# Mixture of values with the softmax weights stationary, scaled by token, in a one-core decoder layer

## The chip, the cores and the metric

The kernel runs on one core of a Trainium2 chip. The metric is device time in microseconds (us), the median of several runs of one program. Five engines work side by side and meet only at semaphores: TensorE (PE, with its weight loads shown apart as PEld), VectorE (DVE), ScalarE (ACT), GpSimd (POOL) and the DMA queue of SyncE (SP).

## The reference, cut to what matters

One pre-norm decoder layer over 128 sequences of 64 tokens, width 128, 16 heads of 8: self attention (rotated, with a decay and a causal mask), cross attention to a context, and a gated MLP. Both attentions end in the same way:

```python
attn = jax.nn.softmax(scores, axis=-1)
out = jnp.einsum('bhqk,bhkd->bhqd', attn, v)
out = jnp.transpose(out, (0, 2, 1, 3)).reshape(b, n, d)
return out @ Wo.T          # cross: concat @ W_o.T + b_o
```

## The kernel before, in words

Two sequences (128 tokens, called a pair) are one work item; there are 64. Every engine runs its own list of calls in `step`, once for each of 72 steps; `at(n)` is the pair that is n steps behind. So a step of TensorE works on pair t of the self attention's input (`at(0)`), pair t-2 of its scores and mixture, t-4 and t-5 of the cross attention and t-7 of the MLP. An engine takes its list strictly in order, so a call that waits holds up all behind it.

`A` is the self attention's state, `B` the cross attention's. Each owns two PSUM banks (`s.scores`), which hold in turn the scores (for the maximum), the transposed scores with the maximum subtracted (`scoresT_first`, `scoresT_rest`), the mixture, and the projection; the next pair's `scores` waits for `x_updated`, which `add_residual` (L757) gives when it has read the projection. A third bank (`s.lin`) holds the inputs turned, then q, k, v, then the turned slots.

`exponent` (L542) writes the unnormalised weights to `s.probs` with keys on the partitions: for each of 8 head pairs a block of 128 columns, the queries of both sequences; the 128 partitions are the 64 keys of two heads. Then, all in fp32:

- `sum_weights` (L936): 8 products. A 128x32 block of constants is stationary, 128 columns of `probs` move, and the four head pairs of a round land on four groups of 32 PSUM partitions. The result is the sum for each query, already repeated for each of a head's 8 rows.
- `mix` (L947): 16 products, with 128x32 of `s.values` stationary and 64 columns of `probs` moving, again on four groups of 32 output partitions.
- `invert` (L746) takes the reciprocal of 128x128 sums on VectorE, while `mix` still runs; `scale_mixed` (L751) multiplies. The result `mixedT` is already transposed, with head and channel on the partitions, as `project` (L960) needs it.

`take_values` (L501) fills `s.values`, four copies on ScalarE for each attention and pair. `mm` (L807) is the helper through which nearly all products go, so they all stand at L808 in the profile and are told apart by their operands; `pe.transpose` calls stand at their own lines (L814, L830, L831, L862).

Of the kernel before, what the change touches and what calls it, by code (L numbers as in the profile page):

```python
# [7 lines left out]
F32 = mybir.dt.float32  # L8
# [39 lines left out]
def constants():  # L48
# [10 lines left out]
    ones = np.zeros((2, SEQ, 2, 4, DH), np.float32)  # L59
    for h2 in range(2):  # L60
        for i in range(2):
            ones[h2, :, i, 2 * i + h2] = 1
    freq = np.float32(np.pi) ** (np.float32(1) - np.arange(0, DH, 2, dtype=np.float32) / np.float32(DH))
    def packed(dt, *parts):
# [9 lines left out]
        "c_float": packed(F32, k[:, None] * freq[None, :], k[:, None], ones.reshape(128, 2 * 4 * DH)),  # L74
# [8 lines left out]
def build(nc, a, out):  # L83
# [4 lines left out]
    with ExitStack() as ctx:  # L88
# [9 lines left out]
        c_float = sb("c_float", [128, DH // 2 + 1 + 2 * 4 * DH])  # L98
        angle, kpos = c_float[:, 0:DH // 2], c_float[:, DH // 2:DH // 2 + 1]
        ones = c_float[:, DH // 2 + 1:].rearrange("p (i m) -> p i m", i=2)  # L100
# [75 lines left out]
        def attention_state(n, bank, score_bank):  # L176
# [9 lines left out]
            s.values = sb(f"{n}_values", [128, 2, 8, 4, 2 * DH])  # L186
# [4 lines left out]
            s.inv_sum = sb(f"{n}_inv_sum", [128, TOK])  # L191
# [21 lines left out]
            s.sums_ready = sem(f"{n}_sums_ready")  # L213
            s.inv_sum_ready = sem(f"{n}_inv_sum_ready")
            s.mixedT_ready = sem(f"{n}_mixedT_ready")
# [69 lines left out]

        def slot_block(s, u, a):
            return s.slots[:, u, a * BLOCK:a * BLOCK + HEADS * SLOT]
# [14 lines left out]
        def _(sp):  # L302
# [54 lines left out]
        def _(pool):  # L357
# [4 lines left out]
            pool.wait_ge(self_values_cleared, 1)  # L362
            pool.memset(A.key_diag[:].bitcast(F32), 0.0).then_inc(self_cleared, 1)
            pool.memset(B.shift[:], 0.0)
            pool.memset(B.values[:], 0.0).then_inc(cross_slots_cleared, 1)
            pool.wait_ge(cross_slots_cleared, 1)
# [100 lines left out]
        def _(act):  # L467
# [33 lines left out]
            def take_values(s, p):  # L501
# [4 lines left out]
                v = s.lin[:, 2 * D:3 * D].rearrange("p (j i t d) -> p j i t d", i=2, t=2, d=DH)  # L506
# [63 lines left out]
            def step(at):  # L570

                self_high(at(1))
                turn_ffn_in(at(7))
# [483 lines left out]
```

## Time and profile before

| | us |
|---|---|
| median of 3 runs | 713.37 |
| the three runs | 712.72, 713.37, 721.03 |
| the profiled execution | 712.84 |
| its span, first to last instruction | 711.1 |

| engine | busy us | share of the span | instructions |
|---|---|---|---|
| TensorE, products | 659.0 | 93% | 18370 |
| TensorE, weight loads | 547.4 | 77% | 18370 |
| VectorE | 576.8 | 81% | 1464 |
| ScalarE | 564.9 | 79% | 1351 |
| GpSimd | 512.4 | 72% | 983 |

The mean granted clock of TensorE is 0.978 of 2.4 GHz. Busy times of TensorE are modelled ends of overlapping products, so what a group of products costs is read from the start of one group to the start of the next, not from its length.

### The profile page before, as it was taken

The page shows a single profiled execution, that of the slowest core. Times are in us where ns is not written, and L with a number is a line of the kernel's source. Part 1 is how long each engine was busy: PE and PEld are TensorE (multiplying, and loading weights), DVE is VectorE, ACT ScalarE, POOL GpSimd, SP SyncE. Part 2 cuts the span into 40 slices and gives each one's busy share as a digit, 9 for nine tenths or more (in the row PEclk, how much of TensorE's full clock was granted, in tenths as well). Part 3 has the DMA queues.
Part 4 walks back from the last instruction along what each step waited for, and adds up shares of the span by engine and source line. Part 5 has one row for each costly group of instructions (what it writes and reads, how often), then busy time and mean ns, then how long its engine had stood idle before and what let it go on. Part 6 is the DMA issues. An engine that isn't in the chain of part 4 may idle for free.

```text
span 711.1 us, 43576 instructions
## 1 busy us (share of the span) xinstructions
PE 659.0 (93%) x18370; PEld 547.4 (77%) x18370; DVE 576.8 (81%) x1464; ACT 564.9 (79%) x1351; POOL 512.4 (72%) x983
## 2 busy tenths in 40 slices
PE   1678999999999999999999999999999999999863
PEld 0467888887888888888788888888888888888752
DVE  6447888888888888888888888888888888888742
ACT  4358888888888888988898889888888888888641
POOL 5346778777777777777777777778777777777642
PEclk9999999999999999999999999999999999999965
DMA  5433122222222222222222222222222222222100
GB/s 157 117 86 83 34 47 47 44 39 43 48 38 44 43 49 42 37 44 48 42 39 44 48 41 42 42 48 45 45 36 46 48 42 38 42 47 46 30 17 12
DMA packets 167762, 34.33 MB, mean 48 GB/s; under 512 B 142096, under 2 KB 167056, under 8 KB 167568
## 3 DMA queue, kind: packets, MB, share of 16 engines
q1 hardware_dynamic: 167136, 31.34, 22.3%
q8 instruction: 146, 2.39, 1.5%
q14 instruction: 48, 0.39, 0.2%
q10 hardware_dynamic: 432, 0.21, 0.1%
HBM read 10.53 MB, written 4.19 MB: 21 GB/s over the span
## 4 chain that ended last, share of the span: by engine, by line
PE 78%; ACT 5%; DMA 4%; SPq 4%; issue 3%; DVE 2%; POOL 2%; POOLq 0%; DVEq 0%; ACTq 0%
PE psum L808 66%; PE psum L862 7%; PE psum L814 3%; SPq L332 3%; DMA self_key_diag<-self_stacked 2%; DMA cross_key_diag<-cross_stacked 1%; ACT cross_probs L544 1%; ACT cross_values L509 1%; PE psum L830 1%; DMA w_int<-in_w_int 1%; PE psum L831 1%; ACT cross_stacked L552 1%; ACT cross_slots L497 1%; ACT self_slots L497 1%; POOL rstd L375 1%
## 5 line engine op out<-in xcount | busy, mean ns | idle before, releaser
L743 DVE TENSOR_REDUCE cross_max_wide<-psum 128x16 f32<-128x1024 f32 x64 | 78.4, 1225 | 36.3 <-PE psum L808 36.3
L397 POOL TENSOR_TENSOR self_slots<-rot,self_slots 128x256 f16<-128x256 f32 x64 | 43.2, 675 | 52.0 <-ACT self_slots L497 52.0
L743 DVE TENSOR_REDUCE self_max_wide<-psum 128x16 f32<-128x1024 f32 x64 | 78.2, 1222 | 2.5 <-PE psum L808 0.7
L552 ACT ACTIVATE self_stacked<-psum 128x1024 f16<-128x1024 f16 x64 | 65.5, 1023 | 17.0 <-PE psum L862 17.0
L544 ACT ACTIVATE cross_probs<-psum 128x1024 f32<-128x1024 f32 x64 | 65.5, 1024 | 5.0 <-PE psum L808 3.4
L544 ACT ACTIVATE self_probs<-psum 128x1024 f32<-128x1024 f32 x64 | 65.5, 1024 | 1.6 <-PE psum L808 1.4
L446 POOL TENSOR_TENSOR ffn_hidden<-ffn_hidden 128x384 f16<-128x384 f32 x64 | 58.5, 914 | 10.1 <-ACT ffn_hidden L568 10.1
L375 POOL TENSOR_TENSOR rstd<-var_eps,minus_half 128x3 f32<-128x3 f32 x70 | 61.6, 880 | 5.5
L552 ACT ACTIVATE cross_stacked<-psum 128x1024 f16<-128x1024 f16 x64 | 65.2, 1018 | 0.0
L748 DVE RECIPROCAL self_inv_sum<-psum 128x128 f32<-128x128 f32 x64 | 61.3, 957 | 4.7 <-PE psum L808 4.7
L385 POOL TENSOR_TENSOR rot<-rot_a,rot_b 128x256 f32<-128x256 f32 x64 | 46.5, 727 | 24.3 <-DVE rot_b L726 17.6
L748 DVE RECIPROCAL cross_inv_sum<-psum 128x128 f32<-128x128 f32 x64 | 60.7, 948 | 2.0 <-PE psum L808 2.0
L808 PE MATMUL psum<-self_stacked,self_key_diag 128*128 128x64 f16 x1024 | 52.9, 196 | 8.0 <-DVE self_max_wide L743 6.1
L539 ACT ACTIVATE cross_shift<-psum 64x64 bf16<-64x64 f32 x64 | 13.9, 217 | 55.0 <-PE psum L808 55.0
L509 ACT ACTIVATE self_values<-psum 64x64 f32<-64x64 f32 x256 | 55.4, 216 | 2.2
L808 PE MATMUL psum<-ffn_inputT,w_in 128*128 128x128 f16 x768 | 55.9, 224 | 1.0 <-ACT ffn_inputT L491 1.0
L808 PE MATMUL psum<-w_both,cross_inputsT 128*128 128x128 f32 (+1 forms) x256 | 56.7, 344 | 0.0
L509 ACT ACTIVATE cross_values<-psum 64x64 f32<-64x64 f32 x256 | 54.9, 214 | 2.2
L808 PEld LDWEIGHTS psum<-self_stacked,self_key_diag 128*128 128x128 f16 x1024 | 43.4, 99 | 16.6 <-DVE self_max_wide L743 7.5
L808 PEld LDWEIGHTS psum<-ffn_inputT,w_in 128*128 128x128 f16 x768 | 44.6, 100 | 14.0 <-issue 12.3
L808 PE MATMUL psum<-cross_stacked,cross_key_diag 128*128 128x64 f16 x1024 | 51.5, 194 | 1.8 <-DMA cross_key_diag<-cross_stacked 1.2
L441 POOL TENSOR_TENSOR cross_slots<-cross_qk,cross_slots 128x256 f16<-128x256 f32 x64 | 43.0, 672 | 14.1 <-ACT cross_slots L497 9.3
(131 smaller groups left out, 2017.9 us busy)
## 6 DMA issues: line engine op xcount, KB each, us to landing
self_key_diag<-self_stacked SPq DMA_DIRECT2D x256, 32.0 KB, 2.3
cross_key_diag<-cross_stacked SPq DMA_DIRECT2D x256, 32.0 KB, 2.0
context<-in_ctx SPq DMA_DIRECT2D x64, 64.0 KB, 2.9
out_x<-x_all SPq DMA_DIRECT2D x64, 64.0 KB, 3.0
x_all<-in_x SPq DMA_DIRECT2D x3, 896.0 KB, 5.5
x_all<-in_x SPq DMA_DIRECT2D x1, 832.0 KB, 5.0
w_int<-in_w_int SPq DMA_DIRECT2D x1, 576.0 KB, 6.4
w_both<-in_w_both SPq DMA_DIRECT2D x2, 256.0 KB, 4.3
```

What stands on the lines that cost most here:

```text
L375: pool.tensor_tensor(rstd[:, t.u], var_eps[:], minus_half[:].broadcast_to([128, 3]), ALU.pow).then_inc(rstd_ready, 1)
L385: pool.tensor_tensor(rot[:].rearrange("p a h d -> p (a h d)"), rot_a[:].rearrange("p a b -> p (a b)"), rot_b[:].rearrange("p a b -> p (a b ...
L397: pool.tensor_tensor(low_slots(A, p.u)[:, :, :, 0:DH], rot[:], high_slots(A, p.u)[:, :, :, 0:DH], ALU.subtract).then_inc(A.low_ready, 1)
L441: pool.tensor_tensor(low_slots(B, p.u)[:, :, :, 0:DH], cross_qk[:], high_slots(B, p.u)[:, :, :, 0:DH], ALU.subtract).then_inc(B.low_ready, 1)
L446: pool.tensor_tensor(F.hidden16[:, 1], F.hidden[:], F.hidden16[:, 0], ALU.subtract).then_inc(F.hidden_low, 1)
L509: last = act.activation(s.values[SEQ * t:SEQ * (t + 1), p.u, 4 * b:4 * b + 4, 0:4:3, t * DH:(t + 1) * DH], v[SEQ * b:SEQ * (b + 1), :, :, ...
L544: act.activation(s.probs[:].rearrange("p (b n) -> p b n", b=2), s.scores, ACT.Exp, scale=SCORE_SCALE).then_inc(s.probs_ready, 1)
L552: act.activation(s.stacked[:, p.u].rearrange("p a n -> p (a n)"), s.lin.bitcast(F16), ACT.Copy).then_inc(s.stacked_ready, 1)
L743: dve.tensor_reduce(s.neg_max, s.scores.rearrange("p b (h k) -> p (b h) k", k=SEQ), AX.X, ALU.max, negate=True).then_inc(s.max_ready, 1)
L748: dve.reciprocal(s.inv_sum[:], s.scores[:, 1, 0:TOK]).then_inc(s.inv_sum_ready, 1)
L808: return pe.matmul(o, lhsT, rhs, start=start, stop=True, skip_group_check=True)
L862: last = pe.transpose(turned[:, at:at + TOK], slot_block(s, p.u, a)[:, g * TOK:(g + 1) * TOK], ident16[:])
```

## The change

`sum_weights` is gone. `mix` now has the weights stationary: for each of the 8 head pairs the whole 128x128 block of `probs` is loaded, and 36 columns move: for each sequence and each head 8 columns of values and one column of ones, in blocks that are zero elsewhere. The output has the queries (both sequences) on the partitions, and next to each head's 8 channels its sum. `invert` takes the reciprocal of those 16 sums for each token in two instructions (one for each sequence, 64 partitions), `scale_mixed` multiplies in two, a new `turn_mixed` turns the 128x128 result on TensorE, and a new `take_mixed` copies it from PSUM on VectorE. Only then does `project` follow. The ones are written once at the start, by GpSimd.

The lists of all five engines are also put in a new order. On TensorE `turn_slots(B)` moves from the end of a step to near the start of the next, `scores(A)` from the start to the end of the step before, and both mixtures stand a few calls elsewhere. On SP the load of the context moves to the head of the step and by two pairs.

```diff
-            s.values = sb(f"{n}_values", [128, 2, 8, 4, 2 * DH])
+            s.values = sb(f"{n}_values", [128, 2, HPAIRS, 2, 2, DH + 1])
-            s.inv_sum = sb(f"{n}_inv_sum", [128, TOK])
+            s.inv_sum = sb(f"{n}_inv_sum", [128, HEADS])
+            s.mixed = sb(f"{n}_mixed", [128, D])
+        def mixed_and_sums(s, b):
+            blocks = s.scores[SEQ * b:SEQ * (b + 1), 0, 0:HPAIRS * 4 * (DH + 1)].rearrange("p (n b x) -> p n b x", b=2, x=2 * (DH + 1))
+            return blocks[:, :, b].rearrange("p n (t c) -> p n t c", c=DH + 1)
+        def turned_mixture(s):
+            return s.scores[:, 0, 3 * TOK:4 * TOK]
@@ sync
+                load_context(at(2))
                 spread_keys(B, at(3))
                 store(at(7))
-                load_context(at(0))
                 spread_keys(A, at(0))
@@ gpsimd, step
-                split_low(at(1))
                 inverse_deviation(at(0))
                 split_max(A, at(2))
                 normalize_cross(at(3))
+                split_low(at(1))
                 split_self(at(0))
@@ scalar, take_values
                 for b in range(2):
                     for t in range(2):
-                        last = act.activation(s.values[SEQ * t:SEQ * (t + 1), p.u, 4 * b:4 * b + 4, 0:4:3, t * DH:(t + 1) * DH],
-                                              v[SEQ * b:SEQ * (b + 1), :, :, t, :], ACT.Copy, scale=1 / W_SCALE if s.causal else 1.0)
+                        last = act.activation(s.values[SEQ * t:SEQ * (t + 1), p.u, :, b, t, 0:DH], v[SEQ * b:SEQ * (b + 1), :, t, :], ACT.Copy, scale=1 / W_SCALE if s.causal else 1.0)
@@ scalar, step
+                turn_ffn_in(at(7))
                 self_high(at(1))
-                turn_ffn_in(at(7))
                 take_stacked(B, at(4))
+                take_shift(A, at(2))
+                ffn_tanh(at(7))
                 self_values(at(1))
-                ffn_tanh(at(7))
-                take_shift(A, at(2))
+                exponent(A, at(2))
+                turn_cross_in(at(3))
                 take_stacked(A, at(1))
-                turn_cross_in(at(3))
-                exponent(A, at(2))
+                hidden_high(at(7))
                 turn_self_in(at(0))
-                hidden_high(at(7))
                 take_shift(B, at(4))
@@ vector
             def invert(s, p):
-                dve.wait_ge(s.sums_ready, index(p, 1))
-                dve.reciprocal(s.inv_sum[:], s.scores[:, 1, 0:TOK]).then_inc(s.inv_sum_ready, 1)
+                dve.wait_ge(s.mixed_ready, index(p, 1))
+                for b in range(2):
+                    last = dve.reciprocal(s.inv_sum[SEQ * b:SEQ * (b + 1)].rearrange("p (n t) -> p n t", t=2), mixed_and_sums(s, b)[:, :, :, DH])
+                last.then_inc(s.inv_sum_ready, 1)
             def scale_mixed(s, p):
-                dve.wait_ge(s.mixed_ready, index(p, 1))
                 dve.wait_ge(s.inv_sum_ready, index(p, 1))
-                dve.tensor_tensor(s.mixedT[:], s.scores[:, 0, 0:TOK], s.inv_sum[:], ALU.mult).then_inc(s.mixedT_ready, 1)
+                for b in range(2):
+                    half = slice(SEQ * b, SEQ * (b + 1))
+                    last = dve.tensor_tensor(s.mixed[half].rearrange("p (n t d) -> p n t d", t=2, d=DH), mixed_and_sums(s, b)[:, :, :, 0:DH],
+                                             s.inv_sum[half].rearrange("p (n t) -> p n t", t=2).unsqueeze(3).broadcast_to([SEQ, HPAIRS, 2, DH]), ALU.mult)
+                last.then_inc(s.mixed_scaled, 1)
+            def take_mixed(s, p):
+                dve.wait_ge(s.mixed_turned, index(p, 1))
+                dve.tensor_copy(s.mixedT[:], turned_mixture(s)).then_inc(s.mixedT_ready, 1)
@@ vector, step
                 scale_mixed(B, at(5))
                 normalize_self(at(0))
+                take_mixed(B, at(5))
                 ffn_gated(at(7))
                 add_residual(B, at(5))
                 ffn_hidden(at(7))
                 maximum(B, at(4))
-                add_qk_bias(at(3))
                 invert(A, at(2))
                 scale_mixed(A, at(2))
+                add_qk_bias(at(3))
+                take_mixed(A, at(2))
                 rotate(at(0))
@@ tensor
-            def sum_weights(s, p):
-                pe.wait_ge(s.probs_ready, index(p, 1))
-                for i in range(2):
-                    for j in range(4):
-                        hp = 2 * j + i
-                        last = mm(s.scores[32 * j:32 * j + 32, 1, 0:TOK], ones[:, i, :], s.probs[:, hp * TOK:(hp + 1) * TOK], i == 0)
-                last.then_inc(s.sums_ready, 1)
             def mix(s, p):
                 pe.wait_ge(s.probs_ready, index(p, 1))
-                for i in range(2):
-                    for b in range(2):
-                        for j in range(4):
-                            hp = 2 * j + i
-                            v = s.values[:, p.u, 4 * b + j, 2 * i:2 * i + 2, :].rearrange("p c d -> p (c d)")
-                            last = mm(s.scores[32 * j:32 * j + 32, 0, SEQ * b:SEQ * (b + 1)], v,
-                                      s.probs[:, hp * TOK + b * SEQ:hp * TOK + (b + 1) * SEQ], i == 0 and b == 0)
+                for hp in range(HPAIRS):
+                    last = mm(s.scores[:, 0, hp * 4 * (DH + 1):(hp + 1) * 4 * (DH + 1)], s.probs[:, hp * TOK:(hp + 1) * TOK],
+                              s.values[:, p.u, hp].rearrange("p b t c -> p (b t c)"), hp == 0)
                 last.then_inc(s.mixed_ready, 1)
+            def turn_mixed(s, p):
+                pe.wait_ge(s.mixed_scaled, index(p, 1))
+                pe.transpose(turned_mixture(s), s.mixed[:], ident[:]).then_inc(s.mixed_turned, 1)
@@ tensor, step
-                scores(A, at(2))
                 turn_ffn(at(7))
                 self_mask(at(2))
-                sum_weights(B, at(5))
+                turn_slots(B, at(4))
+                mix(B, at(5))
                 gate_up(at(7))
-                mix(B, at(5))
+                turn_max(A, at(2))
                 scoresT_first(A, at(2))
-                turn_max(A, at(2))
-                turn_slots(A, at(1))
+                turn_mixed(B, at(5))
+                scoresT_rest(A, at(2))
                 project(B, w_cross_out, at(5))
                 turn_cross(at(3))
-                scoresT_rest(A, at(2))
+                turn_slots(A, at(1))
                 scores(B, at(4))
+                mix(A, at(2))
+                cross_qkv(at(3))
                 turn_self(at(0))
-                cross_qkv(at(3))
-                sum_weights(A, at(2))
-                mix(A, at(2))
                 turn_max(B, at(4))
                 scoresT_first(B, at(4))
+                turn_mixed(A, at(2))
                 self_qkv(at(0))
+                down(at(7))
+                project(A, w_self_out, at(2))
                 scoresT_rest(B, at(4))
-                project(A, w_self_out, at(2))
-                down(at(7))
-                turn_slots(B, at(3))
+                scores(A, at(1))
```

## Rows read from the trace of the kernel before

**Rows 1.** Busy time in a stretch: length, PE, PEld, DVE, ACT, POOL, clock, DMA.

```profile
100.00:600.00 500.00, 495.56 (x14247) 415.22 (x14244) 435.59 (x1092) 432.57 (x1042) 387.58 (x744) 1.00 0.23 43
```

**Rows 2.** Timeline of TensorE's products over one step: start, length, what.

```profile
404.35 0.65 PE L808 MATMUL psum<-self_probs,c_float 128*32 128x128 f32 x16
404.81 0.63 PE L808 MATMUL psum<-self_probs,self_values 128*32 128x64 f32 x32
405.37 0.23 PE L808 MATMUL psum<-c_bfloat,cross_max_wide 128*128 128x64 bf16 x2
...
407.50 0.61 PE L862 MATMUL psum<-ident,cross_slots 128*128 128x128 f16 x8
408.04 0.44 PE L808 MATMUL psum<-self_stacked 32*64 32x64 f16 x32
...
408.97 0.65 PE L808 MATMUL psum<-cross_probs,c_float 128*32 128x128 f32 x16
409.55 0.84 PE L808 MATMUL psum<-ffn_inputT,w_in 128*128 128x128 f16 x12
410.32 0.65 PE L808 MATMUL psum<-cross_probs,cross_values 128*32 128x64 f32 x32
410.91 0.41 PE L808 MATMUL psum<-self_stacked,self_key_diag 128*128 128x64 f16 x8
...
411.21 0.61 PE L862 MATMUL psum<-ident,self_slots 128*128 128x128 f16 x8
411.66 0.46 PE L808 MATMUL psum<-w_both,cross_mixedT 128*128 128x128 f32 x2
...
413.34 0.29 PE L814 MATMUL psum<-ident,self_split 128*128 128x128 f16 x2
413.47 0.87 PE L808 MATMUL psum<-w_both,cross_inputsT 128*128 128x128 f32 x4
414.27 0.65 PE L808 MATMUL psum<-self_probs,c_float 128*32 128x128 f32 x16
```

**Rows 3.** Timeline of TensorE: the sums of self pairs 3 and 64.

```profile
51.91 0.65 PE L808 MATMUL psum<-self_probs,c_float 128*32 128x128 f32 x16
...
665.80 0.65 PE L808 MATMUL psum<-self_probs,c_float 128*32 128x128 f32 x16
```

**Rows 4.** Groups by line: fp32 weight loads; busy us, mean ns, idle before.

```profile
L808 PEld LDWEIGHTS psum<-self_probs,c_float 128*32 128x32 f32 x1024 | 24.3, 110 | 22.1 <-ACT self_probs L544 21.8 <-issue 0.3
L808 PEld LDWEIGHTS psum<-w_both,self_mixedT 128*128 128x128 f32 x128 | 19.7, 193 | 1.1 <-DVE self_mixedT L754 1.1
```

**Rows 5.** Timeline around one projection: its two weight loads, its two products apart.

```profile
401.70 0.30 PEld L808 LDWEIGHTS psum<-w_both,cross_mixedT 128*128 128x128 f32 x2
...
401.73 0.35 PE L808 MATMUL psum<-w_both,cross_mixedT 128*128 128x128 f32 x1
...
401.92 0.28 PE L808 MATMUL psum<-w_both,cross_mixedT 128*128 128x128 f32 x1
```

**Rows 6.** Groups by line: VectorE's reciprocal, scaling, and a small instruction.

```profile
L748 DVE RECIPROCAL self_inv_sum<-psum 128x128 f32<-128x128 f32 x64 | 61.3, 957 | 4.7 <-PE psum L808 4.7
L754 DVE TENSOR_TENSOR self_mixedT<-psum,self_inv_sum 128x128 f32<-128x128 f32 x64 | 18.7, 292 | 6.7
L679 DVE TENSOR_TENSOR decay_rest<-decay_rest,self_slots 128x16 f32<-128x16 f32 x1 | 0.2, 185 | 0.0
```

**Rows 7.** Timeline of ScalarE in the same step: start, length, what.

```profile
399.99 0.90 ACT L509 ACTIVATE self_values<-psum 64x64 f32<-64x64 f32 x4
400.92 0.49 ACT L560 ACTIVATE ffn_tanh<-psum 128x384 f32<-128x384 f32 x1
401.48 0.22 ACT L539 ACTIVATE self_shift<-psum 64x64 bf16<-64x64 f32 x1
...
403.15 1.02 ACT L544 ACTIVATE self_probs<-psum 128x1024 f32<-128x1024 f32 x1
```

**Rows 8.** Timeline of SP's queue: the four key transfers of a self pair.

```profile
403.95 3.65 SPq L332 DMA_DIRECT2D self_key_diag<-self_stacked  x4
```

More of the change, by code:

```diff
@@ L58, in constants @@
         pick[SEQ + j, :, :, :, :, j] = 1
-    ones = np.zeros((2, SEQ, 2, 4, DH), np.float32)
-    for h2 in range(2):
-        for i in range(2):
-            ones[h2, :, i, 2 * i + h2] = 1
     freq = np.float32(np.pi) ** (np.float32(1) - np.arange(0, DH, 2, dtype=np.float32) / np.float32(DH))
@@ L212, in attention_state @@
             s.mixed_ready = sem(f"{n}_mixed_ready")
-            s.sums_ready = sem(f"{n}_sums_ready")
             s.inv_sum_ready = sem(f"{n}_inv_sum_ready")
+            s.mixed_scaled = sem(f"{n}_mixed_scaled")
+            s.mixed_turned = sem(f"{n}_mixed_turned")
             s.mixedT_ready = sem(f"{n}_mixedT_ready")
@@ L362, in _ @@
             pool.wait_ge(self_values_cleared, 1)
+            for t in range(2):
+                pool.memset(A.values[SEQ * t:SEQ * (t + 1), :, :, :, t, DH], 1.0).then_inc(self_values_cleared, 1)
+            pool.wait_ge(self_values_cleared, 3)
             pool.memset(A.key_diag[:].bitcast(F32), 0.0).then_inc(self_cleared, 1)
-            pool.memset(B.shift[:], 0.0)
-            pool.memset(B.values[:], 0.0).then_inc(cross_slots_cleared, 1)
-            pool.wait_ge(cross_slots_cleared, 1)
+            pool.memset(B.values[:], 0.0).then_inc(self_values_cleared, 1)
+            pool.wait_ge(self_values_cleared, 4)
+            for t in range(2):
+                pool.memset(B.values[SEQ * t:SEQ * (t + 1), :, :, :, t, DH], 1.0).then_inc(self_values_cleared, 1)
+            pool.wait_ge(self_values_cleared, 6)
+            pool.memset(B.shift[:], 0.0).then_inc(cross_slots_cleared, 1)
             def inverse_deviation(t):
@@ L935, in sum_weights @@
             @for_live_pairs
-            def sum_weights(s, p):
-                pe.wait_ge(s.probs_ready, index(p, 1))
-                for i in range(2):
-                    for j in range(4):
-                        hp = 2 * j + i
-                        last = mm(s.scores[32 * j:32 * j + 32, 1, 0:TOK], ones[:, i, :], s.probs[:, hp * TOK:(hp + 1) * TOK], i == 0)
-                last.then_inc(s.sums_ready, 1)
-            @for_live_pairs
             def mix(s, p):
                 pe.wait_ge(s.probs_ready, index(p, 1))
-                for i in range(2):
-                    for b in range(2):
-                        for j in range(4):
-                            hp = 2 * j + i
-                            v = s.values[:, p.u, 4 * b + j, 2 * i:2 * i + 2, :].rearrange("p c d -> p (c d)")
-                            last = mm(s.scores[32 * j:32 * j + 32, 0, SEQ * b:SEQ * (b + 1)], v,
-                                      s.probs[:, hp * TOK + b * SEQ:hp * TOK + (b + 1) * SEQ], i == 0 and b == 0)
+                for hp in range(HPAIRS):
+                    last = mm(s.scores[:, 0, hp * 4 * (DH + 1):(hp + 1) * 4 * (DH + 1)], s.probs[:, hp * TOK:(hp + 1) * TOK],
+                              s.values[:, p.u, hp].rearrange("p b t c -> p (b t c)"), hp == 0)
                 last.then_inc(s.mixed_ready, 1)
+            @for_live_pairs
+            def turn_mixed(s, p):
+                pe.wait_ge(s.mixed_scaled, index(p, 1))
+                pe.transpose(turned_mixture(s), s.mixed[:], ident[:]).then_inc(s.mixed_turned, 1)
             @for_live_pairs
```

8 lines of the change are left out of this document (4 added, 4 removed).

## The prediction, on record before the run

> **What bounds the kernel now.** I read the busy times by stretch first. Between 100 and 600 us TensorE is busy for 495.56 of 500 us, with DVE and ACT at 436 and 433 and the granted clock at 1.00 [rows 1]. That alone could mean little, as a product's end is modelled, so I went to the timeline of TensorE for one step. The groups follow each other without idle time, and a step lasts from one self sum to the next: 404.35 to 414.27, 9.92 us [rows 2]. Over the long run it is (665.80 - 51.91) / 61 = 10.06 us [rows 3]; the 0.14 us above 9.92 are now and then a wait. So a step is TensorE's queue, end to end, and what a group costs is the distance to the start of the next.
>
> **What is removed from TensorE.** By those distances [rows 2]: sum A 404.35 to 404.81 = 0.46; mix A to 405.37 = 0.56; sum B 408.97 to 409.55 = 0.58; mix B 410.32 to 410.91 = 0.59. Together 2.19 us a step. The 24 small products of an attention are cheap because four run on four groups of output partitions: 16 instructions of 128 columns in 0.46 us are 29 ns each.
>
> A second saving is hidden in the neighbours. The eight turns of B's slots take 0.54 us where products of another tile shape follow (407.50 to 408.04), the same eight turns of A's slots 0.45 where the same shape follows (411.21 to 411.66) [rows 2]. A change of tile shape thus costs 0.09 us. By the lists of calls, the old order changes shape 11 times a step and the new one 6 times (before and after `scores(A)`, the mask and `scores(B)`). Three of the five saved are within the 2.19; the other two give 0.18. (The Trainium skill, TensorEngine Tiling (Array Packing), section Key Properties, says that changing the tiling mode drains TensorE; this is that drain, by the trace 0.09 us each.)
>
> **What the new mixture costs.** Eight fp32 products with 128x128 stationary. An fp32 product is two load and product instructions: 64 projections stand as 128 loads [rows 4]. So 16 loads and 16 products of 36 columns. The 36 columns are little; by the 29 ns for 128 columns on four groups, i.e. 4 x 29 = 116 for the whole array, they are about 33 ns. What matters is the load, and I read it twice.
> First, by length: a 128x32 fp32 load lasts 110 ns, a 128x128 one 193 [rows 4]. 96 more columns cost 83 ns, 0.86 a column, so 128 columns take 111 ns.
> Second, by a projection: two loads, the first at 401.70, both over 0.30 us, the second 0.19 long, so the second starts at 401.81. The first product is recorded from 401.73 for 0.35, the second from 401.92 for 0.28 [rows 5]. The 0.07 or 0.08 too much in the first is waiting for its weights, so it really starts at 401.81, just when the next load starts. A load thus takes 0.11 us, can begin only when the product before it has begun, and the product after it begins when it ends. The chain load, product, load is 0.11 us a link however few columns move.
> So a mixture is 16 x 0.11 = 1.76 us, against 1.02 (A) and 1.17 (B) now. That is the term on which this prediction stands. Bounds: from below 33 ns a link if loads were free (0.53 us), from above the 193 ns that a whole load record lasts (3.1 us). I take 0.11, as both readings give it.
> The Trainium skill speaks against this change: TensorE: Matmul & The Clock Gate, section Weight-path perf modes, says that the fast weight load is not used for FP32, and its section LDWEIGHTS puts a load at columns / 1.2 ns, by which 16 loads are 1.71 us instead of 1.76 and the step is 0.1 us shorter. Against that, its section Back-to-back issue gap puts a sustained load and product pair at about 81 ns, by which the two mixtures would be 2.6 us and the step 0.9 us shorter than below.
>
> **The turns and the queue's sum.** `turn_mixed` is one fp32 instruction of 128 columns: 0.11 us by the link above, 0.12 with its lead, 0.24 for both. Bounds for one: 0.06 as a 16-bit turn (0.45 / 8) and 0.30 as a whole projection (two such links and a lead). Queue of a step after: 9.92 - 2.19 - 0.18 + 2 x 1.76 + 0.24 = 11.31 us. With nothing waiting this is already 1.25 us above 10.06.
>
> **What waits.** Before, the reciprocal ran beside `mix`. Now `turn_mixed` sits behind mixture, reciprocals and scaling, and in TensorE's queue all else is behind `turn_mixed`. DVE's price: the two reciprocals have 16 elements a partition instead of 128. Bounds: 0.15 as the shortest instructions of 16 elements (one has 0.185) and 0.96 if it did not shrink [rows 6]; I take 0.22, as the old one is 7 ns an element and 16 elements are nearer the small row. Scaling is 2 x 0.29, as half the partitions save no time per element. Together 1.02. DVE's total hardly changes: it loses 0.96 + 0.29 and gains 1.02 + 0.29 for `take_mixed`.
> The step has two halves.
> From mix B to mix A, counted from the start of mix B. TensorE's work: old stretch 410.32 to 414.27 = 3.95, less mix B 0.59, turn_self 0.13 and cross_qkv 0.80, plus gate_up 0.68 (0.77 less a shape change), mixture 1.76, turn 0.12: 4.99 us [rows 2]. `turn_mixed(B)` comes up at 1.76 + 0.68 + 0.30 = 2.74; the mixture is visible at about 1.96, DVE is ready at 2.98, TensorE sees it at 3.06: 0.3 of waiting, 5.3 us. ACT gives a second limit: `take_shift(A)` starts about 0.26 after `turn_max(A)` at 2.44, i.e. 2.70, then tanh, self_values and exponent A stand behind it. By rows 7, where long ACT instructions overlap by 0.1, these are 0.12 + 0.39 + 0.92 + 1.02, to 5.15, and 0.17 later (exponent over at 404.17, sum at 404.35 [rows 2, 7]) mix A starts: 5.32 us. Both say 5.3.
> From mix A to mix B: 11.31 - 4.99 = 6.32 of work. `turn_mixed(A)` comes up at 1.76 + 0.71 + 0.13 + 0.07 + 0.23 = 2.90 and is ready at 3.06: 0.16 of waiting. `exponent(B)` is covered by scores A, turn_ffn, mask and slots B. 6.47 us.
> Step after: 5.32 + 6.47 = 11.8 us.
>
> **The moves that I cost at nothing.** `scores(A)` at the end of a step only turns the loop. `add_qk_bias` now waits behind invert and scale A, ready about 0.5 us later; behind it cross_high, cross_values and exponent B, and these end before mix B is due. GpSimd's `split_low` behind `normalize_cross` has to be done before `turn_slots(A)`, over 2 us later; without that cover it costs 0.8. SP's four self key transfers take 3.65 us to issue [rows 8]; they now start after `take_stacked(A)`, about 1.5 us after the start of mix A, are issued at 5, and are needed by the next `scoresT_first(A)` at 6.47 + 2.5 = 9.0. The context load, ahead of the cross key transfers, waits for nothing and lands about a step early. Setup: fewer values to clear, two small writes more, beside loads of several us.
>
> **The sum.** 61 steps x (11.8 - 10.06) = 106 us. Head and tail hold three more self and three more cross mixtures, where the longer chain (mixture, scaling, turn, copy) shows as up to 1.7 us each, less where something else is late: 8 us. Span 711.1 + 106 + 8 = 825; the profiled execution has 1.7 us outside its span (712.84), so 827. The median of the runs shown, 713.37, is 0.5 above that execution, which I leave out.
>
> **Rivals.**
> 1. The waits vanish behind slack I misjudge, and only the queue counts: 61 x 1.25 + 8 = 84, so 797 us. For it: each wait above is only 0.2 to 0.3 us, as large as my error on DVE's price. Against it: ACT's row of four instructions ahead of mix A has rows for all its terms. Chance 0.16.
> 2. The waits are longer (reciprocal at 0.4 to 0.5, semaphores slower, loads of two mixtures with more lead): 12.3 us a step or more, 61 x 2.3 + 9 = 149, so 860 us and above. Chance 0.10. A reciprocal that did not shrink at all would put 1.5 us on each half, some 1000 us.
> 3. Weight loads are hidden (the other side). If a link cost g, the queue is 11.31 - 3.52 + 32g; it is no longer than the old 9.92 from g = 0.066 us down. At the 0.056 of a 16-bit turn the queue is 9.6, with the waits above about 10.0: 709 us, no change. At 0.033 it is 8.8 and ACT's and DVE's 8.7 a step bound it with some waits: 9.3, so 665. For it: no row has a short fp32 product behind a full load. Against it: the first product of rows 5 waits for its weights although nothing else holds it. Chance 0.05 no change, 0.04 faster.
> 4. Loads are fetched before the product ahead of them begins, but not wholly hidden: a link between 0.07 and 0.10. At 0.08 the step is 11.8 - 32 x 0.03 = 10.8 us, 764 us in all; 730 to 790 for the case. Against it: in rows 5 the second load starts only when the first product does. Chance 0.04. (The 81 ns a pair of the Trainium skill, TensorE: Matmul & The Clock Gate, section Back-to-back issue gap, would be this case.)
>
> **Chances and range.** My forecast (a step of 11.5 to 12.1: 805 to 850 us) 0.61; rivals 1 and 2 0.26; 3 and 4 0.13. Slower by over 2%, about what can be told from no change here: 0.61 + 0.26 + 0.04 = 0.91; within 2% 0.05; faster 0.04. The range leaves out rivals 3 and 4 and the far end of 2, about 0.2: 790 to 860.
>
> **What would show it.** After: 2048 loads from self_probs and from cross_probs together with 128 columns each, mean near 193 ns, starting 0.11 us apart, and a mixture of 1.76 us from its first product to the next group. `turn_mixed` preceded by a short idle of TensorE ended by DVE; idle before mix A ended by ACT. Steps of 11.8 us. DVE's reciprocals near 0.2 us. If links are shorter than 0.066, or the reciprocal stays near 0.9, I am wrong in kind; if the step is 11.3, my waits are wrong.

## The result

The changed kernel takes 853.1 us (four runs, 852.53 to 857.68) against 716.02 for the kernel before on the same chips: 1.191 times as long, 95% interval 1.185 to 1.196. I had forecast 827, range 790 to 860. The span of the profiled execution is 851.6 against 711.1, so 140.5 us are to be placed.

The busy times of a long stretch of the changed kernel (length, PE, PEld, DVE, ACT, POOL, clock, DMA), to be set against [rows 1]:

```profile
300.00:500.00 200.00, 193.68 (x3699) 174.63 (x3698) 152.43 (x460) 141.97 (x346) 128.31 (x247) 1.00 0.20 36
```

TensorE is still in work 97% of the time, at full clock; DVE went from 0.87 to 0.76 and ACT from 0.87 to 0.71, as the step grew around them. There are fewer products than before (18.5 instead of 28.5 a us) and more time in weight loads (0.87 instead of 0.83). The engine that bounded the kernel got longer work.

The timeline of TensorE over one step, answering to [rows 2]:

```profile
402.81 0.63 PE L829 MATMUL psum<-cross_shift,pick 128*128 128x64 bf16 x16
403.37 0.44 PE L829 MATMUL psum<-self_stacked 32*64 32x64 f16 x32
...
404.31 0.62 PE L883 MATMUL psum<-ident,cross_slots 128*128 128x128 f16 x8
404.76 1.93 PE L829 MATMUL psum<-cross_values,cross_probs 128*128 128x36 f32 x16
406.52 0.84 PE L829 MATMUL psum<-ffn_inputT,w_in 128*128 128x128 f16 x12
407.20 0.22 PE L829 MATMUL psum<-c_bfloat,self_max_wide 128*128 128x64 bf16 x2
407.25 0.40 PE L829 MATMUL psum<-self_stacked,self_key_diag 128*128 128x64 f16 x8
407.93 0.33 PE L968 MATMUL psum<-ident,cross_mixed 128*128 128x128 f32 x1 [0.28 <-DVE cross_mixed L766]
408.10 0.40 PE L829 MATMUL psum<-self_stacked,self_key_diag 128*128 128x64 f16 x8
...
410.23 1.97 PE L829 MATMUL psum<-self_values,self_probs 128*128 128x36 f32 x16
412.04 0.90 PE L829 MATMUL psum<-w_both,cross_inputsT 128*128 128x128 f32 x4
...
412.95 0.40 PE L829 MATMUL psum<-cross_stacked,cross_key_diag 128*128 128x64 f16 x8
413.45 0.33 PE L968 MATMUL psum<-ident,self_mixed 128*128 128x128 f32 x1
413.62 0.65 PE L829 MATMUL psum<-w_self,self_inputsT 128*128 128x384 f16 x3
...
416.90 1.93 PE L829 MATMUL psum<-cross_values,cross_probs 128*128 128x36 f32 x16
```

A step is 404.76 to 416.90, 12.14 us. Mixture B runs from 404.76 to 406.52, 1.76 us; mixture A from 410.23 to 412.04, 1.81. Before each turn (L968) there is a gap: the eight 64-column products at 407.25 need 0.23, so TensorE was free at 407.48 and the turn came at 407.93, 0.45 later; at 412.95 likewise 0.27. A turn takes 0.17 until the next group. VectorE's part of the first gap, reciprocals and scaling of B, from its timeline:

```profile
406.73 0.52 DVE L758 RECIPROCAL cross_inv_sum<-psum 64x16 f32<-64x16 f32 x2 [1.08 <-PE psum L829]
407.28 0.59 DVE L766 TENSOR_TENSOR cross_mixed<-psum,cross_inv_sum 64x128 f32<-64x128 f32 x2
```

The scaling ends at 407.87 and the turn starts at 407.93. There is no gap before mix A.

Per step, from the distances between starts of groups, against the 9.92 of before: the two mixtures 3.57 for 2.19, +1.38; two turns +0.33; waits ahead of the turns +0.72; what is left, changes of tile shape and the leads of other groups, -0.20. That is 12.15, the step but for rounding. Over the long run (mixture of self pair 3 to that of pair 64) the mean step is 12.17 instead of 10.06, over 61 steps +128.4 us. Pair 3 is reached 4.1 us later, and what follows pair 64 takes 8.0 us more: 140.5 together. The granted clock has little part in these ends: ahead of pair 3 it was half in one stretch of 3.4 us in both kernels, and behind pair 64 it was half for 28.4 us before (from 682.6 on) and for 31.7 us now (from 819.9 on). Those 3.3 us more are worth at most 1.7. Two more stretches of half clock, at 65.5 and 79.2 us, lie within the steps and make the mean 12.17 instead of 12.14.

The single loads inside a mixture, three neighbouring windows of the weight loads:

```profile
404.82 0.30 PEld L829 LDWEIGHTS psum<-cross_values,cross_probs 128*128 128x128 f32 x2
...
404.93 0.30 PEld L829 LDWEIGHTS psum<-cross_values,cross_probs 128*128 128x128 f32 x2
...
405.04 0.30 PEld L829 LDWEIGHTS psum<-cross_values,cross_probs 128*128 128x128 f32 x2
```

They start 0.11 us apart although only 36 columns move between them. Whether a load may begin before the product ahead of it has begun, as I had assumed it may not, these rows do not show: loads one right behind the other, each 0.11 us, would look the same. The groups by line show the same load length as the projection's in [rows 4], and VectorE's terms of [rows 6]:

```profile
L829 PEld LDWEIGHTS psum<-self_values,self_probs 128*128 128x128 f32 x1024 | 121.1, 194 | 3.1 <-ACT self_probs L553 0.5
...
L758 DVE RECIPROCAL self_inv_sum<-psum 64x16 f32<-64x16 f32 x128 | 32.7, 255 | 52.9 <-PE psum L829 52.1
L766 DVE TENSOR_TENSOR self_mixed<-psum,self_inv_sum 64x128 f32<-64x128 f32 x128 | 36.9, 289 | 3.1
```

### The profile page after: what moved, and what is told of

It is laid out like the page before. It is cut to its first block, busy times and chain, and to the rows that moved or that the text cites. A ratio compares the mean times of both kernels' runs of the same rounds, so it can differ in the third digit from the quotient of the medians.

```text
span 851.6 us, 35900 instructions
## 1 busy us (share of the span) xinstructions
PE 776.6 (91%) x14402; PEld 693.3 (81%) x14402; DVE 606.8 (71%) x1848; ACT 559.9 (66%) x1351; POOL 511.5 (60%) x987
## 4 chain that ended last, share of the span: by engine, by line
PE 74%; DVE 15%; issue 7%; DMA 1%; POOL 1%; ACT 1%; SPq 0%; POOLq 0%; DVEq 0%
PE psum L829 59%; PE psum L883 7%; PE psum L968 5%; DVE self_inv_sum L758 4%; DVE cross_inv_sum L758 4%; DVE cross_mixed L766 3%; DVE self_mixed L766 3%; PE psum L835 2%; PE psum L851 1%; PE psum L852 1%; DMA w_int<-in_w_int 1%; DMA ident<-in_c_eye 0%; POOL ffn_hidden L456 0%; POOL rstd L385 0%; ACT cross_probs L553 0%
## 5 line engine op out<-in xcount | busy, mean ns | idle before, releaser
L829 PE MATMUL psum<-self_values,self_probs 128*128 128x36 f32 x1024 | 128.4, 283 | 0.3 <-ACT self_probs L553 0.3
L829 PE MATMUL psum<-cross_values,cross_probs 128*128 128x36 f32 x1024 | 125.1, 279 | 1.8 <-ACT cross_probs L553 1.8
L829 PEld LDWEIGHTS psum<-self_values,self_probs 128*128 128x128 f32 x1024 | 121.1, 194 | 3.1 <-ACT self_probs L553 0.5
L829 PEld LDWEIGHTS psum<-cross_values,cross_probs 128*128 128x128 f32 x1024 | 121.0, 194 | 2.5 <-ACT cross_probs L553 2.5
L491 ACT ACTIVATE self_inputsT<-psum 128x256 f16<-128x256 f16 x64 | 24.5, 383 | 96.7 <-PE psum L835 96.7
L758 DVE RECIPROCAL cross_inv_sum<-psum 64x16 f32<-64x16 f32 x128 | 32.7, 255 | 76.1 <-PE psum L829 75.2
L553 ACT ACTIVATE cross_probs<-psum 128x1024 f32<-128x1024 f32 x64 | 65.5, 1023 | 19.2 <-PE psum L829 18.9
L758 DVE RECIPROCAL self_inv_sum<-psum 64x16 f32<-64x16 f32 x128 | 32.7, 255 | 52.9 <-PE psum L829 52.1
L548 ACT ACTIVATE self_shift<-psum 64x64 bf16<-64x64 f32 x64 | 13.9, 217 | 80.7 <-PE psum L829 80.7
L402 POOL TENSOR_TENSOR cross_max_wide<-cross_max_wide 128x16 bf16<-128x16 f32 x64 | 14.0, 218 | 70.8 <-DVE cross_max_wide L752 70.8
```

The lines of the kernel that those rows point to most:

```text
L553: act.activation(s.probs[:].rearrange("p (b n) -> p b n", b=2), s.scores, ACT.Exp, scale=SCORE_SCALE).then_inc(s.probs_ready, 1)
L758: last = dve.reciprocal(s.inv_sum[SEQ * b:SEQ * (b + 1)].rearrange("p (n t) -> p n t", t=2), mixed_and_sums(s, b)[:, :, :, DH])
L829: return pe.matmul(o, lhsT, rhs, start=start, stop=True, skip_group_check=True)
```

## The experiments

Theory: the loss is the chain load, product, load at 0.11 us a link, 32 links a step, and behind it the waits ahead of the turns. Rivals: that stream and load add up; that the new order of the engines is the loss; that it is the turn with its waits. Steps below are means from self pair 3 to pair 64. The edits are shown in part, against the changed kernel where nothing else is said.

**1. More columns, same loads (`wide108`).** 108 of 128 possible columns move in each product instead of 36.

```diff
-                    last = mm(s.scores[:, 0, hp * 4 * (DH + 1):(hp + 1) * 4 * (DH + 1)], s.probs[:, hp * TOK:(hp + 1) * TOK],
-                              s.values[:, p.u, hp].rearrange("p b t c -> p (b t c)"), hp == 0)
+                    m = min(hp, HPAIRS - 3)
+                    last = mm(s.scores[:, 0, m * 4 * (DH + 1):(m + 3) * 4 * (DH + 1)], s.probs[:, hp * TOK:(hp + 1) * TOK],
+                              s.values[:, p.u, m:m + 3].rearrange("p n b t c -> p (n b t c)"), hp == 0)
```

> The new kernel with 108 moving columns in each product of the mixture instead of 36, the loads unchanged (the extra columns are surplus, so the mixture's values are not the layer's). Load theory: the link from one 128-column fp32 load to the next is 0.112 us and hides whatever streams below that; 108 columns stream for about 0.09 to 0.10, so the step stays 12.14 us and the time 853, at most 858. Rival, load and stream add up (0.08 + 0.03): each of 16 links grows by about 0.06 us, the step by 1.9, the time to about 970.

Measured 856.1 us, step 12.24. Three times the columns cost 0.07 us a step. The timeline of TensorE:

```profile
405.06 1.99 PE L829 MATMUL psum<-cross_values,cross_probs 128*128 128x108 f32 x16
406.88 0.83 PE L829 MATMUL psum<-ffn_inputT,w_in 128*128 128x128 f16 x12
```

The mixture is 1.82 us for 1.76. My estimate for that 0.06 is the last product, which streams 72 columns more, 0.065 us at the 116 ns for 128 columns of the prediction. Load and stream do not add; the load alone sets the link.

**2. The same products with 16-bit weights (`new_half`).**

```diff
-            s.values = sb(f"{n}_values", [128, 2, HPAIRS, 2, 2, DH + 1])
+            s.values = sb(f"{n}_values", [128, 2, HPAIRS, 2, 2, DH + 1], F16)
-            s.probs = sb(f"{n}_probs", [128, HPAIRS * TOK])
+            s.probs = sb(f"{n}_probs", [128, HPAIRS * TOK], F16)
```

> The new kernel with the softmax weights and the values rounded to 16-bit floats for the mixture; same products, order and waits. Load theory: 8 loads and products of about 0.03 us instead of 16 of 0.112, a mixture of 0.25 us instead of 1.78, the queue 12.1 - 3.0 = 9.1 us with the present waits and some more (the turn now comes up before VectorE is done, ScalarE's four instructions ahead of mix A): step 9.5 to 10.1, time 690 to 730. Rival, the new order and the waits behind the turn are the loss: 820 or more.

Measured 741.8 us (1.041 of before, 1.037 to 1.045), step 10.47. Mixture and waits, from its timeline of TensorE:

```profile
405.00 0.36 PE L829 MATMUL psum<-cross_values,cross_probs 128*128 128x36 f16 x8
405.20 0.83 PE L829 MATMUL psum<-ffn_inputT,w_in 128*128 128x128 f16 x12
406.52 0.23 PE L829 MATMUL psum<-c_bfloat,self_max_wide 128*128 128x64 bf16 x2 [0.49 <-POOL self_max_wide L402]
406.62 0.39 PE L829 MATMUL psum<-self_stacked,self_key_diag 128*128 128x64 f16 x8
407.26 0.33 PE L968 MATMUL psum<-ident,cross_mixed 128*128 128x128 f32 x1 [0.24 <-DVE cross_mixed L766]
```

The mixture falls from 1.76 to 0.20 us: 8 loads and products of 0.025. Load format and number together take 111 us out of the 853; the same rounding takes 20 out of the kernel before (experiment 3), so about 90 of the 137 us hang on fp32. The narrower products come with it, but by experiment 1 columns count for little: the 32 slow loads are most of the loss. The step lost 1.70 and not the 3.1 that the two mixtures lost, because TensorE now waits for what they had covered: `turn_max(A)` comes up at about 405.88 and starts at 406.52, behind the maximum (DVE) and its split (POOL). My range, 690 to 730, allowed too little for this; a long product group is also cover.

**3. 16-bit weights in the kernel before (`old_half`).** Weights, values and ones rounded, products and order as before; the edit is against the kernel before.

```diff
-            s.values = sb(f"{n}_values", [128, 2, 8, 4, 2 * DH])
+            s.values = sb(f"{n}_values", [128, 2, 8, 4, 2 * DH], F16)
-            s.probs = sb(f"{n}_probs", [128, HPAIRS * TOK])
+            s.probs = sb(f"{n}_probs", [128, HPAIRS * TOK], F16)
...
-        "c_half": np.eye(128, dtype=np.float16),
+        "c_half": np.concatenate([np.eye(128), ones.reshape(128, 2 * 4 * DH)], axis=1).astype(np.float16),
```

> The kernel before with weights, values and the ones rounded to 16-bit floats for sums and mixture; same products and order. If what counts is instructions and streamed columns, each fp32 product's two halves become one: sums 0.46 to 0.25, mixture 0.56 to about 0.33, so TensorE's queue falls from 9.9 to about 9.0 and the step to 9.2 to 9.5 as ScalarE and VectorE (8.7 of work each) begin to bound it: 660 to 680 us. If the step were held by something else than TensorE's queue: 710.

Measured 691.5 us, 0.973 of before (0.967 to 0.979), step 9.75. Faster than both kernels, at the price of rounding, but by only 0.31 us a step. By distances on its timeline sum A is 0.12 us, mix A 0.29 (without 0.37 of waiting behind it), sum B 0.23 and mix B 0.40, so 1.15 us left TensorE's queue. Waits took their place, such as the 0.37 us for GpSimd's split of the maximum:

```profile
401.99 0.23 PE L809 MATMUL psum<-c_bfloat,cross_max_wide 128*128 128x64 bf16 x2 [0.37 <-POOL cross_max_wide L393]
```

So the kernel before is not far from its next bounds, and my 660 to 680 took too little account of them. With 16-bit weights too the old products in the old order are 50 us faster than the new ones in the new order.

**4. The new order, the old products (`old_body_new_order`).**

```diff
+                sum_weights(B, at(5))
                 mix(B, at(5))
...
+                sum_weights(A, at(2))
                 mix(A, at(2))
...
-                turn_mixed(B, at(5))
...
-                take_mixed(B, at(5))
```

> The order of all five engines as in the new kernel, but sums, mixture and scaling as before (sums stand right ahead of each mixture, no turn, no copy). Load theory: TensorE's queue is 9.92 - 0.19 = 9.7 us (two changes of tile shape fewer); mix A waits for ScalarE's chain shift, tanh, values, exponent by 0.3 to 0.5, so 10.0 to 10.2 us a step and 705 to 725 us. Rival, the order is a loss of its own: 760 or more.

Measured 738.9 us, 1.037 of before (1.033 to 1.041), step 10.43. So the order alone costs 27 us with the old products, more than I expected. It moves `turn_self` so close ahead of `self_qkv` that ScalarE's copy between them isn't done, on TensorE's timeline:

```profile
408.32 0.27 PE L814 MATMUL psum<-ident,self_split 128*128 128x128 f16 x2
408.44 0.22 PE L808 MATMUL psum<-c_bfloat,cross_max_wide 128*128 128x64 bf16 x2
408.49 0.40 PE L808 MATMUL psum<-cross_stacked,cross_key_diag 128*128 128x64 f16 x8
409.07 0.66 PE L808 MATMUL psum<-w_self,self_inputsT 128*128 128x384 f16 x3 [0.18 <-ACT self_inputsT L481]
```

408.49 plus 0.23 is 408.72, so 0.35 us are lost here, and 0.25 likewise ahead of `scoresT_rest(A)`, which waits for its shift. In the changed kernel these two places lie behind the wait for the turn, which hides them; experiment 6, without the turn, has both again.

**5. The new products, the old order (`new_body_old_order`).** The edit is shown against the kernel before, the calls that the old order has to take in.

```diff
+                turn_mixed(B, at(5))
                 project(B, w_cross_out, at(5))
...
+                turn_mixed(A, at(2))
                 project(A, w_self_out, at(2))
...
+                take_mixed(B, at(5))
                 add_residual(B, at(5))
```

> The new mixture in the order of the kernel before; turn_mixed stands right ahead of project, take_mixed right ahead of add_residual. Load theory: the queue is about 11.5 us, and now the turn waits for VectorE (B by 0.7) and each project for turn and copy (0.7 and 0.7): 13.4 us a step, about 925 us. Rival, the new order is what costs: below 853.

Measured 990.8 us (1.387, 1.380 to 1.395), step 14.36. The new order is not what costs in the changed kernel: without it the new products take 138 us more. The waits stand on TensorE's timeline:

```profile
407.41 0.33 PE L968 MATMUL psum<-ident,cross_mixed 128*128 128x128 f32 x1 [0.50 <-DVE cross_mixed L766]
...
408.57 0.49 PE L829 MATMUL psum<-w_both,cross_mixedT 128*128 128x128 f32 x2 [0.83 <-DVE cross_mixedT L773]
...
415.36 0.49 PE L829 MATMUL psum<-w_both,self_mixedT 128*128 128x128 f32 x2 [0.67 <-DVE self_mixedT L773]
```

By distances they are 0.66, 0.99 and 0.81 us, 2.46 for the 0.72 of the changed kernel. I had expected 925 us, 66 too few: my own terms, a queue of 11.5 and three waits of 0.7, make a step of 13.6 and not the 13.4 that I wrote, and the waits are longer. The clock has a part too. It was half in 13 stretches, 44 us, between pair 3 and pair 64; the median step is 14.14, the mean 0.22 above it, some 13 us in all.

**6. Without turn and copy (`no_turn`).** `project` takes the unturned mixture.

```diff
-                turn_mixed(B, at(5))
-                turn_mixed(A, at(2))
-                take_mixed(B, at(5))
-                take_mixed(A, at(2))
...
-                pe.wait_ge(s.mixedT_ready, index(p, 1))
-                mm(s.scores[:, 1, 0:D], s.mixedT[:], w, True).then_inc(s.projected, 1)
+                pe.wait_ge(s.mixed_scaled, index(p, 1))
+                mm(s.scores[:, 1, 0:D], s.mixed[:], w, True).then_inc(s.projected, 1)
```

> The new kernel without turn_mixed and take_mixed: project takes the mixture unturned (so its result is another). This prices turn, copy and their waits. My theory: the stretch mix B to mix A is also held by ScalarE (turn_max, shift, tanh, values, exponent, 5.43 of 5.47 us), so it loses only 0.04; the stretch mix A to mix B loses turn 0.165 and wait 0.22: 11.75 us a step, 828 us. Rival, only TensorE's queue counts: 0.9 us less a step, 798 us.

Measured 833.8 us, step 11.82 with most steps at 11.80. The total is near my 828, but not for my reason. On its timeline of TensorE,

```profile
401.17 1.98 PE L827 MATMUL psum<-self_values,self_probs 128*128 128x36 f32 x16
...
407.76 1.93 PE L827 MATMUL psum<-cross_values,cross_probs 128*128 128x36 f32 x16
```

mixture A to mixture B takes 6.59 us (6.67 in the changed kernel) and so the other stretch 5.21 (5.47). ScalarE's four instructions thus do not hold the stretch before mix A at 5.43, but they do hold it now, at 5.21. Its timeline ahead of the mix A of 401.17, and then the same two rows in the changed kernel ahead of the mix A of 410.23:

```profile
399.14 0.93 ACT L519 ACTIVATE self_values<-psum 64x64 f32<-64x64 f32 x4
400.10 1.02 ACT L553 ACTIVATE self_probs<-psum 128x1024 f32<-128x1024 f32 x1
```

```profile
407.94 0.92 ACT L519 ACTIVATE self_values<-psum 64x64 f32<-64x64 f32 x4
409.00 1.02 ACT L553 ACTIVATE self_probs<-psum 128x1024 f32<-128x1024 f32 x1
```

Without the turn `exponent(A)` starts 0.03 us after the values are copied and mix A 0.05 after `exponent(A)` ends. In the changed kernel `exponent(A)` starts 0.14 after the values, as it waits for the end of `scoresT_rest(A)`, and mix A comes 0.21 after its end, as TensorE is still in its own queue. So there TensorE with its wait sets the 5.47. The other stretch gained 0.08 and not 0.39, because `self_qkv` then waits for ScalarE's copy, as in experiment 4. Turn, copy and their waits are worth 0.35 us a step, 19 us, though they fill 1.05 us of the changed kernel's step: other waits come up when they go.

**7. The turns later (`turn_later`).**

```diff
-                turn_mixed(B, at(5))
                 scoresT_rest(A, at(2))
-                project(B, w_cross_out, at(5))
+                turn_mixed(B, at(5))
                 turn_cross(at(3))
                 turn_slots(A, at(1))
+                project(B, w_cross_out, at(5))
...
-                turn_mixed(A, at(2))
                 self_qkv(at(0))
+                turn_mixed(A, at(2))
                 down(at(7))
```

> The new kernel with turn_mixed(B) behind scoresT_rest(A), project(B) behind turn_slots(A), and turn_mixed(A) behind self_qkv, so that VectorE is done when the turns come up. Theory as for no_turn: mix B to mix A is held by ScalarE and gains 0.04, mix A to mix B gains its wait of 0.22: 837 us. Rival, both waits are gained: 0.5 us a step, 822 us. A third: the copy ahead of project(A) becomes the new wait, no gain, 853.

Measured 940.6 us. None of my three expectations. Two things happened. First, the waits ahead of the turns went and a longer one came: `project(B)` is later, so the residual is, and `scores(B)`, which needs its banks, stands. Others came too, such as the one ahead of `self_qkv` of experiments 4 and 6. Second, the clock. Timeline and stretches of the same run:

```profile
419.67 0.44 PE L829 MATMUL psum<-w_both,cross_mixedT 128*128 128x128 f32 x2
420.59 0.44 PE L829 MATMUL psum<-cross_stacked 32*64 32x64 f16 x32 [0.47 <-DVE x_all L780]
420.96 1.98 PE L829 MATMUL psum<-self_values,self_probs 128*128 128x36 f32 x16
```

```profile
409.00:422.80 13.80, 12.97 (x235) 11.43 (x234) 9.59 (x29) 8.64 (x21) 8.27 (x17) 1.00 0.18 33
422.90:426.10 3.20, 3.20 (x21) 2.31 (x21) 1.51 (x5) 1.46 (x6) 1.40 (x3) 0.50 0.30 52
426.30:440.00 13.70, 12.82 (x234) 11.11 (x233) 9.86 (x31) 8.42 (x21) 7.66 (x16) 1.00 0.16 27
```

A full-clock step is 12.94 us. But again and again, as here right behind the wait and a mixture, the granted clock falls to half, 1.2 GHz, for some microseconds: 34 such stretches, 120 us in all, lie between start and tail. In the changed kernel there are three, 10 us. The mean step is 13.59, 0.65 above the full-clock one, 40 us over 61 steps.

**8. The same with more columns (`turn_later_wide`).** `turn_later` with the edit of experiment 1.

> turn_later with 108 moving columns in each product of the mixture instead of 36 (surplus columns, so the mixture's values are not the layer's). In turn_later the full-clock step is 12.94 us, and 34 stretches of half clock lie between the ramp and the tail, mean granted clock 0.92. Theory: these fall on steps whose short mixtures and waits leave TensorE streaming little; with 108 columns at the same 0.11 us link they go, the step is 13.0 to 13.1 us throughout and the time about 905 us. Rival, they come from the idle waits alone: clock again 0.92, about 945 us.

Measured 899.7 us, step 12.97. Order, waits and loads are the same, three times the columns stream, and the kernel is 41 us faster. The stretch 300 to 500 us of `turn_later` and of this run:

```profile
300.00:500.00 200.00, 189.93 (x3276) 163.23 (x3276) 134.28 (x411) 124.51 (x305) 114.93 (x219) 0.92 0.17 31
```

```profile
300.00:500.00 200.00, 187.22 (x3432) 163.58 (x3433) 141.89 (x431) 131.80 (x324) 120.00 (x229) 1.00 0.18 33
```

The long wait is there as before, on the second run's timeline of TensorE:

```profile
416.47 0.44 PE L829 MATMUL psum<-cross_stacked 32*64 32x64 f16 x32 [0.48 <-DVE x_all L780]
```

The two runs differ in the moving columns alone; TensorE's busy share is not higher in the second, and its granted clock is full. So of `turn_later`'s 87 us over the changed kernel about 41 are clock and the rest waits, and the rival, that the idle waits alone bring the clock down, is out.

**9 to 11. Saving tile changes in the kernel before.** The order puts `mix(B)` beside `sum_weights(B)`; then, in a second step, `project(B)` behind `turn_cross`. The edits are against the kernel before.

```diff
                 sum_weights(B, at(5))
-                gate_up(at(7))
                 mix(B, at(5))
+                gate_up(at(7))
...
-                project(B, w_cross_out, at(5))
                 turn_cross(at(3))
+                project(B, w_cross_out, at(5))
```

> The kernel before with mix(B) moved ahead of gate_up, right behind sum_weights(B): two changes of tile shape fewer a step at 0.09 us each. Theory, TensorE's queue bounds: step 10.06 to 9.88, 700 us, a ratio of 0.984. Rival, something behind it waits by as much (tanh comes half a microsecond later, or the scaling before the projection): ratio 1.00. A third: a longer wait, as in old_body_new_order: 1.01 or more.

> old_half (weights, values and ones in 16-bit floats) with mix(B) right behind sum_weights(B). If TensorE's queue still counts, 61 x 0.19 = 11 us less than old_half's 692: 681 us. If ScalarE, VectorE and their chain hold the step (9.75 us in old_half): 692, no change.

> adjacent with project(B) moved behind turn_cross, so that the 0.13 us of waiting for cross_mixedT that ate the saving is covered by 0.22 us of turns. Theory, the wait in front of the projection is all that ate it: step 9.93 to 9.75, 700 us, a ratio of 0.984 to before. Rival, ScalarE's exponent or the residual of B is next in line at once: ratio 0.995 to 1.00.

`adjacent`: 709.9 us, ratio 0.998 (0.996 to 1.000), step 10.06, no change. The 0.19 us are saved and given back on the same timeline: eight turns of A's slots need 0.45, and the next group, `project(B)`, came 0.67 after they began. It waited for VectorE's scaling, which ended at 411.29.

```profile
410.68 0.61 PE L862 MATMUL psum<-ident,self_slots 128*128 128x128 f16 x8
411.35 0.49 PE L808 MATMUL psum<-w_both,cross_mixedT 128*128 128x128 f32 x2
```

```profile
411.00 0.29 DVE L754 TENSOR_TENSOR cross_mixedT<-psum,cross_inv_sum 128x128 f32<-128x128 f32 x1
```

`adjacent_late_project`: 705.6 us, ratio 0.990 (0.988 to 0.993), step 9.98. Here `turn_cross` meets the next latecomer, GpSimd's `cross_normed`:

```profile
409.29 0.14 PEld L830 LDWEIGHTS psum<-ident,cross_normed 128*128 128x128 f32 x1 [0.24 <-POOL cross_normed L413]
```

so about half of the saving stays. It is the fastest version in fp32, by 1% against the kernel before. With 16-bit weights (`old_half_adjacent`) the adjacent order brings nothing: 693.9 us, ratio 0.975 (0.973 to 0.978), against 0.973 without it.

## Why the prediction was right, and where it was off

The bound, the cost of the new mixture and the way of the change were right in their mechanism; 853 lies in the range, above the 805 to 850 of my main forecast and below the 860 of rival 2.

- **What bounds the kernel: right.** TensorE's queue, read as distances between groups, gave 9.92; the same way of reading gives the 12.14 of after. What experiments 2 and 3 took from TensorE's queue moved the time, though never in full.
- **The link of 0.11 us: right.** Measured 0.11 between loads, 1.76 and 1.81 us a mixture for 1.76 forecast. Experiment 1 shows that it is the load and not the columns, and experiment 2 that with 16-bit loads it falls to 0.025. The Trainium skill's rule that I set against the change (TensorE: Matmul & The Clock Gate, sections LDWEIGHTS and Weight-path perf modes: columns / 1.2 ns, no fast load for FP32) gives 0.107, and the trace agrees at 0.11. The 81 ns that section Back-to-back issue gap of the same page has for a sustained pair at 128 columns do not hold for fp32 weights here: 111 ns.
- **Tile changes: right in size.** -0.20 us for -0.18, as what is left of the step and so with the leads of other groups in it.
- **Turns: too small.** 0.33 us a step for 0.24; each takes 0.17 instead of 0.12 where it comes up after a wait. In `turn_later_wide`, with no wait ahead, the turn of A takes 0.11 (420.64 to 420.75) and that of B 0.14. That it is the turn's own load, with nothing to hide behind, is my reading and not shown.
- **Waits ahead of the turns: too small, the main miss of the sum.** 0.45 and 0.27 us, 0.72 together, where I had 0.48. VectorE's path is 1.14 us (406.73 to 407.87) for my 1.02: two reciprocals of 0.255, not 0.22, and gaps between dependent instructions. So the turn of B was ready 3.17 us after the start of its mixture for my 3.06, and that of A 3.22. All of VectorE's work in a step grew from 8.8 to 9.3 us, where I had it hardly change; it is not what bounds.
- **"Both say 5.3": the two limits before mix A were both off, one each way.** The step that failed is that idle time before mix A would be ended by ScalarE. There was none: TensorE's own queue with the longer wait for the turn took 5.47 us. ScalarE's limit is real but lower. Experiment 6 shows it at 5.21 for my 5.32: `take_shift(A)` begins at 2.69 and `exponent(A)` ends at 5.16, for my 2.70 and 5.15, but mix A follows after 0.05 us and not 0.17. The 0.17 of [rows 2] and [rows 7] was time in which TensorE was still busy with `cross_qkv`.
- **"The moves that I cost at nothing": wrong for one.** I didn't look at `turn_self` moved close to `self_qkv`. With the old products (experiment 4) this and the shift's wait are 0.6 us a step; under the new ones the wait for the turn covers them. So it cost the forecast nothing, which was luck.
- **Head and tail: 12 us for 8.** At most 1.7 of the 12 are clock, by the stretches of half clock given with the result. That the rest is the longer chain was not tried separately.
- **A step against a mean.** I set a step with nothing now and then, 11.8, against a mean that holds 0.14 us of that, 10.06, without a reason. Measured it is 0.03 (12.14 and 12.17), so that the omission cost little.
- In all: steps +128.4 us for +106, ends +12.1 for +8; the terms too small are waits and turns, 0.33 us a step, the mixtures' leads, 0.05, and a mean step 0.03 above the full-clock one. Rival 2, the longer waits, was the direction of the miss; its 860 was not reached.

## What to carry to other kernels

Before making the wide operand stationary, count weight loads and their length in that number format, not the products or the columns: with 128x128 fp32 stationary a product of 36 columns cost as much as one of 108, and 24 small products on four column groups were 40% cheaper than 8 whole ones. A step that puts a dependent round trip (scale, turn, copy) between two products of a full in-order queue needs something behind it to fill the time, here 1.4 us from the end of the mixture's group to the start of the turn (406.52 to 407.93), and moving it later did not help here, as what frees the banks moved with it. A saving in such a queue comes back only as far as the next latecomer: 0.19 us saved gave 0.00, then 0.08.

## What the runs showed of the hardware that I had not expected

- The granted clock fell to 1.2 GHz in a kernel where TensorE was recorded busy 95% of the time from 300 to 500 us: 34 stretches, mean 0.92. With 108 instead of 36 columns behind the same loads and waits it was 1.00 from 300 to 500 us, for 0.92 (experiments 7 and 8). Why is open. In `new_body_old_order` it fell 13 times between pair 3 and pair 64, with TensorE recorded busy 85%.
- The reciprocal of 64x16 elements takes 255 ns, of 128x128 957 [rows 6]: an eighth of the elements a partition, over a quarter of the time.
- Products of 36 columns with 16-bit 128x128 weights follow each other in 0.025 us, load included (experiment 2).
